# Node-table lookups and a sort scatter redistributed among the stages of a two-part graph network kernel

### Which function is being tuned?

```python
h = jnp.maximum(_layernorm(x), 0.0)
for layer in range(2):                                   # N=50000, E=25000, D=128
    dense = zeros((n + 1, 5, d)).at[dst, slot].set(h[src])   # slot: the edge's place at its node
    filled = where(mask, dense, W @ blank + b)
    hc = a * h + einsum('nmd,m->nd', sort(filled, axis=1), cw) + cb
    mu, var = hc.mean(0), hc.var(0)                      # statistics
    h = h + (hc - mu) / sqrt(var + EPS) * g + be         # apply
x = x + h
h = jnp.maximum(_layernorm(x), 0.0)
for step in range(5):
    messages = h[src] @ W_msg.T + b_msg
    agg = segment_sum(messages, dst, num_segments=n)
    ...                                                  # r, z, n as in a GRU
    h = (1 - z) * n + z * h
x = x + h
```

### Which lines change?

The destination lookups move from apply0 to init, where four columns go ahead of each of the 49 copies of node numbers on GpSimd; they are now done on the sorted order, so that the scatter carries the destination's table index instead of the looked-up row. The source lookups are split: columns 0 to 119 in statistics(0), 120 to 195 at the start of apply0. The vector engine works out the sort positions inside apply0, ahead of chunk 16, and the block of its own is gone. Then GpSimd scatters columns 0 to 125 in apply0 and 126 to 195 in statistics(1).

```diff
+LK0 = 120
+SO0 = 126
...
         def statistics(layer, table, idx, cols, j0, j1, scatter):
...
-                    pool_work(pool)
+                    pool_columns(pool, s_col, table, idx, cols, j0, j1, scatter)
+                    columns_done(pool, s_col, j1 - j0)
...
         def apply0():
...
-                    pool_work(pool)
+                    pool_columns(pool, s_look, node_tab, src_at, look, LK0, EC, False)
+                    pool.wait_ge(s_slot, 1)
+                    pool_columns(pool, s_sort, sort_tab, sort_at, pair, 0, SO0, True)
+                    columns_done(pool, s_sort, SO0)
...
+                    def slots():
+                        st4 = Steps(dve, s_dv4)
...
+                        columns_done(dve, s_look, EC - LK0)
+                        do(nc.vector.tensor_copy(pf[:], look[:, :, 0]))
...
+                        do(nc.vector.tensor_copy(pair[:, :, 0], dst_at[:]))
+                        do(nc.vector.tensor_copy(pair[:, :, 1], look[:, :, 1]))
+                        dve.sem_inc(s_slot, 1)
+
                     for i in range(NCH):
+                        if i == NCH // 3:
+                            slots()
                         dve.wait_ge(s_o, i + 1)
...
-        statistics(0, lambda pool: pool_columns(pool, "lks", node_tab, src_at, look, False))
-        apply0(lambda pool: pool_columns(pool, "lkd", node_tab, dst_at, pair, False))
-        s_dv4 = sem("s4_dve")
...
-            @block.vector
...
-                do(nc.vector.tensor_copy(pair[:, :, 0], pair[:, :, 1]))
-                do(nc.vector.tensor_copy(pair[:, :, 1], look[:, :, 1]))
+        statistics(0, node_tab, src_at, look, 0, LK0, False)
+        apply0()
         convolve(1)
-        statistics(1, lambda pool: pool_columns(pool, "srt", sort_tab, sort_at, pair, True))
+        statistics(1, sort_tab, sort_at, pair, SO0, EC, True)
...
                 nc.gpsimd.memset(agg[:], 0.0).then_inc(s_pl, 1)
+                pool.wait_ge(s_w, 16 * 7)
                 for i in range(HALF):
+                    for j in range(TPC * i, TPC * (i + 1)):
+                        pool.indirect_dma_start(found[:, j, :], None, node_tab,
+                                                bass.IndirectOffsetOnAxis(ap=sorted_[:, j, 0:1], axis=0)
+                                                ).then_inc(s_found, 16)
                     pool.wait_ge(s_xin[i % XR], 16 * (i // XR + 1))
                     nc.gpsimd.tensor_copy(ids[:, :, i, :], xb[i % XR][:, :, :, D].bitcast(I32)).then_inc(s_id, 1)
...
-                do(nc.vector.tensor_copy(srow[:], sorted_[:, :, 0]))
-                table_rows(nc, st, srow[:], row_p[:], row_t[:])
...
+                dve.wait_ge(s_found, 16 * EC)
+                do(nc.vector.tensor_copy(srow[:], found[:, :, 1]))
+                table_rows(nc, st, srow[:], row_p[:], row_t[:])
```

More of the change, by code:

```diff
@@ L645, in _, with columns_done, pool_columns @@
                 sp.wait_ge(s_out3, 32)
[L647 to L660, removed]
-            for par in range(2):
-                pool.wait_ge(s_dma[par], 16 * JG * (NG // 2))
+        def columns_done(eng, s_done, count):
+            for par in range(2):
+                n = sum(1 for j in range(count) if j // JG % 2 == par)
+                if n:
+                    eng.wait_ge(s_done[par], 16 * n)
+        def pool_columns(pool, s_done, table, idx, cols, j0, j1, scatter):
+            for j in range(j0, j1):
+                i, first = (j - j0) // JG, (j - j0) % JG == 0
+                if i >= 2 and first:
+                    pool.wait_ge(s_done[i % 2], 16 * JG * (i // 2))
+                at = bass.IndirectOffsetOnAxis(ap=idx[:, j:j + 1], axis=0)
+                if scatter:
+                    ins = pool.indirect_dma_start(table, at, cols[:, j, :], None, bounds_check=EPAD - 1,
+                                                  oob_is_err=False)
+                else:
+                    ins = pool.indirect_dma_start(cols[:, j, :], None, table, at)
+                ins.then_inc(s_done[i % 2], 16)
         def convolve(layer):
@@ L852, in convolve, with statistics @@
             retire()
-        def statistics(layer, pool_work):
+        def statistics(layer, table, idx, cols, j0, j1, scatter):
             n = f"st{layer}_"
@@ L862, in statistics @@
             s_rt = stage_sem(n + "rt")
+            s_col = [stage_sem(n + "columns0"), stage_sem(n + "columns1")]
             c = ExitStack()
@@ L946, in build, with apply0 @@
         bn_t = [sb(f"bn_t{i}", [P, D]) for i in range(2)]
-        def apply0(pool_work):
+        def apply0():
             s_in = [stage_sem(f"ap_in{i}") for i in range(AR)]
@@ L954, in apply0 @@
             s_r = stage_sem("ap_rows")
+            s_look = [stage_sem("ap_look0"), stage_sem("ap_look1")]
+            s_slot = stage_sem("ap_slot")
+            s_sort = [stage_sem("ap_sort0"), stage_sem("ap_sort1")]
+            s_dv4 = stage_sem("ap_slots")
             c = ExitStack()
@@ L959, in apply0 @@
                 ps = [pb(f"ap_ps{i}", [P, RT, D], F32, c) for i in range(2)]
+                pf = sb("pf", [P, EC], F32, c)
+                pi4 = sb("pi4", [P, EC], I32, c)
+                pj4 = sb("pj4", [P, EC], I32, c)
+                pg = sb("pg", [P, EC], F32, c)
+                ph = sb("ph", [P, EC], F32, c)
                 block = c.enter_context(nc.Block())
@@ L996, in _, with do @@
                     sh = bn_t[0][:].unsqueeze(1).to_broadcast([P, RT, D])
+                    def slots():
+                        st4 = Steps(dve, s_dv4)
+                        def do(ins):
+                            st4.mark(ins)
+                            st4.wait()
+                        columns_done(dve, s_look, EC - LK0)
+                        do(nc.vector.tensor_copy(pf[:], look[:, :, 0]))
+                        do(nc.vector.tensor_tensor(pf[:], pf[:], occ[:], ALU.add))
+                        do(nc.vector.tensor_copy(pi4[:], pf[:]))
+                        do(nc.vector.tensor_scalar(pj4[:], pi4[:], P - 1, None, ALU.bitwise_and))
+                        do(nc.vector.tensor_copy(pg[:], pj4[:]))
+                        do(nc.vector.tensor_scalar(pj4[:], pi4[:], 7, None, ALU.logical_shift_right))
+                        do(nc.vector.tensor_copy(ph[:], pj4[:]))
+                        do(nc.vector.scalar_tensor_tensor(pf[:], pg[:], float(EC), ph[:], ALU.mult, ALU.add))
+                        do(nc.vector.tensor_copy(pg[:], edge_src[:, 0:EC]))
+                        do(nc.vector.tensor_scalar(pg[:], pg[:], float(NPAD), None, ALU.is_ge))
+                        do(nc.vector.scalar_tensor_tensor(sort_at[:], pg[:], float(FAR), pf[:], ALU.mult, ALU.add))
+                        do(nc.vector.tensor_copy(pair[:, :, 0], dst_at[:]))
+                        do(nc.vector.tensor_copy(pair[:, :, 1], look[:, :, 1]))
+                        dve.sem_inc(s_slot, 1)
                     for i in range(NCH):
+                        if i == NCH // 3:
+                            slots()
                         dve.wait_ge(s_o, i + 1)
@@ L1219, in build @@
         s_id = stage_sem("i_ids")
+        s_found = stage_sem("i_found")
         c5 = ExitStack()
@@ L1230, in build @@
             rankf = sb("i_rank", [P, EC], F32, c5)
+            found = sb("i_found", [P, EC, 2], I32, c5)
             row_p = sb("i_row_p", [P, EC], I32, c5)
```

### What does the profiler show before the change?

How to read it: one execution, slowest core, us unless ns; L and a number is a source line. 1 busy time by engine, 2 the same in 40 slices (tenths; PEclk the granted TensorE clock), 3 DMA queues, 4 the chain that set the end, 5 groups by cost and what they waited for, 6 DMA issues and landing times. The chain is left out here.

```text
span 6276.4 us, 59776 instructions
## 1 busy us (share of the span) xinstructions
PE 3927.7 (63%) x13552; PEld 2143.0 (34%) x13552; DVE 4012.2 (64%) x8207; ACT 2470.4 (39%) x4771; POOL 3386.8 (54%) x3449
## 2 busy tenths in 40 slices
PE   3664444910054483000388999999998998896498
PEld 1331222400022231000266555555555554453344
DVE  5776665318766621888577776776677667764266
ACT  3664222201122220111265764574466447543333
POOL 3554777777477777677400740271056017567767
PEclk8777666965576686555699999999999999997599
DMA  5563111827611172877387653464355346664244
GB/s 217 213 219 109 47 46 43 290 75 269 197 45 46 46 253 80 225 204 210 111 260 241 196 166 131 156 203 137 131 185 180 131 142 204 188 217 130 53 126 124
DMA packets 574539, 979.60 MB, mean 156 GB/s; under 512 B 98392, under 2 KB 250862, under 8 KB 573980
## 3 DMA queue, kind: packets, MB, share of 16 engines
q1 hardware_dynamic: 459580, 761.44, 37.2%
q0 software_dynamic: 100544, 163.41, 9.7%
q10 hardware_dynamic: 14112, 51.39, 2.1%
HBM read 543.13 MB, written 438.34 MB: 156 GB/s over the span
## 5 line engine op out<-in xcount | busy, mean ns | idle before, releaser
L1608 POOL DMA_INDIRECT r_G<-msg_tab,srow x980 | 924.6, 943 | 1273.7 <-DMA msg_tab<-r_m 958.6
L849 PE MATMUL cv_psO<-cv_V,cv_cwi 128*128 128x448 f32 x896 | 476.9, 700 | 963.5 <-DVEq L835 963.5
L849 PEld LDWEIGHTS cv_psO<-cv_V,cv_cwi 128*128 128x128 f32 x896 | 219.6, 253 | 1220.9 <-issue 698.8
L1682 PE MATMUL r_psS<-r_sel,r_G 128*128 128x129 f32 x1960 | 325.6, 316 | 277.9 <-DMA r_G<-msg_tab,srow 159.4
L1787 DVE TENSOR_TENSOR agg<-r_psS,agg 128x129 f32 x980 | 283.4, 289 | 322.2 <-PE r_psS L1682 244.7
L1129 POOL DMA_INDIRECT x_tab<-a_r,node_pos x392 | 379.7, 969 | 164.0 <-issue 114.6
L715 POOL DMA_INDIRECT o_tab<-cv_ob,put_idx x392 | 387.9, 990 | 144.6 <-issue 113.6
L1651 PE MATMUL r_psHN<-r_hin,whh 128*128 128x512 f32 x882 | 456.8, 600 | 9.6 <-DMA r_hin<-ht_tab 9.5
L1656 PE MATMUL r_psR<-r_hin,whh 128*128 128x512 f32 x882 | 452.4, 595 | 0.0
L707 POOL DMA_INDIRECT cv_M<-h_tab,gat_src x392 | 373.6, 953 | 119.5 <-issue 119.5
L1417 PE MATMUL i_psNext<-i_rank,row 128*128 128x196 f32 x2 | 1.0, 613 | 679.4 <-DVEq L1343 679.4
(11 more groups left out here) (263 smaller groups left out, 10049.1 us busy)
## 6 DMA issues: line engine op xcount, KB each, us to landing
r_hin<-ht_tab SPq DMA_DIRECT2D x441, 256.0 KB
msg_tab<-r_m SPq DMA_DIRECT2D x392, 256.0 KB
ht_tab<-r_hnew SPq DMA_DIRECT2D x343, 256.0 KB
o_tab<-o_blank SPq DMA_DIRECT2D x98, 512.0 KB, 6.3
st_h<-h_tab SPq DMA_DIRECT2D x98, 512.0 KB, 3.6
st_o<-o_tab SPq DMA_DIRECT2D x98, 512.0 KB, 4.7
i_x<-x_tab SPq DMA_DIRECT2D x49, 528.0 KB
r_x<-x_tab SPq DMA_DIRECT2D x98, 264.0 KB, 2.9
```

The lines of the kernel that those rows point to most:

```text
L849: ins = nc.tensor.matmul(psO[:, h, 0:HW], cwi[m][:], V[i % 2][m][:, HW * h:HW * (h + 1)], start=m == 0, stop=m == 3)
L1608: pool.indirect_dma_start(G[g % GR][:, q, :], None, msg_tab[s % 3], bass.IndirectOffsetOnAxis(ap=srow[:, j:j + 1], axis=0)).then_inc(s_g[g ...
L1682: nc.tensor.matmul(psS[q // 2][:, q % 2, 0:SW], G[g % GR][:, q, :], sel[g % 2][:, q, :], start=True, stop=True).then_inc(s_sel, 1)
```

### How long did it take before?

| | us |
|---|---|
| median of three runs (lowest, highest) | 6271.82 (6267.71, 6286.63) |
| the profiled execution's own time | 6278.22 |
| its span | 6276.4 |
| POOL (GpSimd) busy | 3386.8, 54% |
| DVE busy | 4012.2, 64% |
| PE busy | 3927.7, 63% |

### Faster or slower?

Run time went down by 3.3%.

The kernel after takes 6070.78 us (median of four runs, 6056.33 to 6077.2), the kernel before 6271.0 us beside it. The ratio is 0.9669, 95% interval 0.9653 to 0.9684, so the change saves 3.3%, about 200 us. The prediction said 6092 us with a range from 6074 to 6112: the direction holds, and the gain is larger than forecast, beyond the range.

A forecast was written before the change was run, and what follows sets the result against it. GpSimd alone was taken to end both statistics stages. The sum was 6271.8 - 91 - 95 + 2 (apply0) + 4 (init) = 6092 us, range 6074 to 6112.

The forecast's parts named there:

- what ends these stages: Both statistics stages: GpSimd ends last, working alone for about 91 us and 95 us; after the change the vector engine's tail ends the first.
- that 120 lookups fit: First statistics stage: 120 lookups at 1.07 us plus 0.3 us issue take about 165 us of a stage of 180.
- its two main terms, 91 and 95 us: Ends of the two statistics stages: time of GpSimd alone beside an idle chip, 91 us and 95 us, would go.
- Two small charges: Losses added to the forecast sum outside the statistics stages: 2 us in apply0 and 4 us in init.
- 4 us net: Init: first loads wait for later copies, 3 to 8 us lost, less 1.5 us for index steps gone; 4 us summed.
- charged 2 us: Apply0: 4 us of vector steps and some waiting against the removed block's steps and barrier; 0 to 5 us lost.
- The foreseen wait of the vector engine for the lookups: Apply0: chunk 16 comes just when the lookups land, so the vector engine may wait some microseconds.
- the 13 steps: Apply0: 13 vector steps, 4 us, move into the stream.
- The strongest other way: Init: lookups hold load-buffer copies or clog a DMA queue, stretching 49 groups from 7 to 11 us; costs 196 us, giving 6282 us.

### Why the prediction had the right cause and too small a gain

**The main cause.** The kernel became 200 us faster because GpSimd no longer ends the two statistics stages. They shrank from 281.9 to 184.0 us and from 285.2 to 182.4 us, 200.7 us together. With all source lookups and all scatters put back into them, and nothing else undone, the kernel took 6260.8 and 6260.4 us in two comparisons (ratios 0.9969 and 0.9979 to the kernel before, where the whole change has 0.9669). So of the 3.31% that the change saves, 3.0 to 3.1 come from this spread, some 190 us. With the scatter alone put back it took 6166.2 us, with the lookups alone 6163.9 us: the stages pay one by one.

**Right: what ends these stages.** The prediction read from the timeline that VectorE had its last result at 1288.9 us while GpSimd's last lookup started at 1379.3, and likewise at 2408 and 2502 us, and that 120 lookups and 70 scatters end before the stream. After the change GpSimd is done at 1283.6 us, 1.2 us ahead of VectorE, and in the second stage 66 us ahead.

**Right by a narrow margin: that 120 lookups fit.** The prediction gave them 165 us of a stage of 180, at 1.37 us each. They took 182, from the stage's start at 1101.6 to the end of the drain at 1283.6: the first column started at 1102.70 us and the 120th at 1280.38, which is 1.49 us from one to the next, a pause of 3.25 us included. The 1.37 us were the mean over all 196 columns before the change, and the columns issued after the stream had ended took only 1.25 us each (0.94 and 0.30 us idle). Of the 15 us of slack that the prediction counted on 1.2 were there; that VectorE still ended the stage was luck.

**Where it failed: the size of its two main terms, 91 and 95 us.** The prediction expected the two statistics stages to become shorter by 91 and 95 us. They became shorter by 97.9 and 102.8 us, 14.7 us more together, and with that alone the time falls from 6092 to 6077. The prediction took the distance from VectorE's last results (1288.9 and 2407.9 us) to the start of GpSimd's last column, as if both were followed by an equal tail. They are not. From the start of GpSimd's last column to the next stage it was 10.12 us (10.0 in the second), from the start of VectorE's last instruction 1.26 us. The difference is GpSimd's closing drain of 6.91 us, some 1.4 us in which the last column lands, and a last instruction that is 0.65 us longer. (In the first stage the stream itself took 1.7 us longer after the change, which is why the term is not larger still.) With 150 lookups in the first stage, so that GpSimd ended it again but with fewer columns behind its pause, the drain took 3.16 us and the tail 6.33 us: the tail follows the drain and is no fixed cost of the barrier. In the Trainium skill, the page "Perfetto Trace Analysis" (section "DMA Instruction — SWDGE (GPSIMD)") says that such an instruction's end in the profile is when its descriptors are written and not when the data have moved. The trace agrees: before the change the last lookup ends at 1380.28 us, and GpSimd is past its wait for the landing only at 1381.7, with the drain from 1381.8.

**Two small charges that did not come.** Init was charged 4 us net for 196 more lookups. It took 388.5 us after 388.6: GpSimd had room, at 123 us busy of 200, and a DMA share of 0.83 in place of 0.80 cost nothing. Apply0 with its positions was charged 2 us; it took 307.9 us after 309.3. The foreseen wait of the vector engine for the lookups was 0.33 us, and the 13 steps took 4.1 us, as much as in the block that went. As this stage varied from 298.8 to 311.7 us between two executions of one kernel, its 1.4 us are no finding. These two terms together were 7.5 us too high. With the two mis-sized terms the sum becomes 6092 - 14.7 - 7.5 = 6069.8 us, where 6070.8 were measured. Neither error alone leads below the range, whose lower end was 6074; both together did, by 3.2 us.

**The rest.** The stages ahead of statistics(0), where the change does nothing, took between 1100.4 and 1107.4 us in seven traces, with the kernel before at the upper end. The two spans lie 207.3 us apart and the medians 200.2 us; 5.8 us of the former lie in these stages.

**The strongest other way did not happen.** It had the lookups stretch each of the 49 groups of init from 7 to 11 us. It did not: init as a whole took 388.5 us after 388.6.

**What stays open.** The destination lookups in init and the folded block are worth 0.2 to 0.3% beyond the spread (ratios 0.9969 and 0.9979, both intervals below 1). A likely place is apply0. It holds 196 columns before and 202 after the change, and took 309.3 us (with the block of the positions) and 307.9 us. With no columns, with 76 and with 126 it took 298.8, 298.6 and 301.4 us, in executions within 3 us of their kernels' medians. And putting columns back into the statistics stages cost 6 to 13 us less time than these stages grew. So columns there seem to cost up to 9 us, which the change, with as many columns as before, does not save. It is not shown: another execution without a column, 19 us above its kernel's median, had 311.7 us. A kernel with only the lookups or only the block changed was not tried.

### What carries over to other kernels?

Where a stage ends with one engine alone, and the DMA share of that stretch is near nothing (0.02 to 0.04 here), its work is worth its full time if it can be spread over stages whose stream is longer; cut it until the stream ends the stage, and no further. Count the tail with it: take the distance from the last instruction to the next stage's first one, for the engine that ends the stage before and for the one that will end it afterwards, and look at the drain at the block's end, which the busy times do not hold. Leave more slack than a mean over the whole trace suggests: beside the stream of statistics(0) a column took 1.49 us, alone 1.25. GpSimd, with 9 us of work in 200 in init, took on four columns per group there for nothing that the stage's length shows.

### What did the runs show of the hardware?

In the statistics stages and in apply0, GpSimd's drain at the block's end lasts longer the more indirect DMAs it issued since a pause. In long unbroken rows the issue stops once, ahead of the 114th column of a row: by 3.25 us idle in the kernel after, in place of 0.30, and by 1.05 us in that with 150 lookups. Rows of the kernel after, where 1272.87 is the 114th column:

```profile
1267.67 1.95 POOL L667 DMA_INDIRECT look<-node_tab,src_at  x1 [0.30 <-issue]
1272.87 0.95 POOL L667 DMA_INDIRECT look<-node_tab,src_at  x1 [3.25 <-issue]
```

| stage | columns | columns since the pause | drain, us |
|---|---|---|---|
| apply0, no columns | 0 | 0 | 0.03 |
| statistics(0), after | 120 | 7 | 0.71 |
| statistics(0), 150 lookups | 150 | 37 | 3.16 |
| statistics(1), after | 70 | 70 (no pause) | 5.77 |
| apply0, scatter put back | 76 | 76 (no pause) | 6.25 |
| statistics(0), before | 196 | 83 | 6.91 |

From 7 columns to 83 this is (6.91 - 0.71) / 76 = 0.082 us per column of 128 descriptors. In apply0 after the change, 76 lookups, a wait of 9.6 us and 126 scatters ended with 13 columns since a pause (ahead of the 114th scatter) and a drain of 1.20 us; so the count began anew after the wait. The convolutions do not fit this count: they have 395 columns with other data, the last wait of 6.15 us stands ahead of the 389th in the first one before the change, and the drain is 8.6 us. What GpSimd does in the drain the trace does not show.

In the Trainium skill, the page "VectorE: DVE Perf Modes" (section "The DRAIN you can't avoid") speaks of drains of about 12 ns on all five engines, which come with every program. VectorE's 17 ns at the block's end is of that size. GpSimd's is up to 8.6 us in these traces, and it delays the next stage wherever GpSimd ends the one before.
